# One stream of 32 attention tiles instead of a loop over pairs of batches; norm's scaling on ScalarE; the experts' second bias on VectorE

**Profiler page.** The page is one execution under the profiler, slowest core; times in us unless marked ns, Lnnn a source line. Parts: engine busy times, 40 slices in busy tenths (PEclk is TensorE's granted clock), DMA queues, the critical chain, the costliest instruction groups (busy, mean ns, idle before and its releaser), DMA issues.

```text
span 692.5 us, 14966 instructions
## 1 busy us (share of the span) xinstructions
PE 596.7 (86%) x3797; PEld 497.5 (72%) x3798; DVE 350.3 (51%) x1039; ACT 270.2 (39%) x638; POOL 156.4 (23%) x210
## 2 busy tenths in 40 slices
PE   4999988899548998889950789999999999999992
PEld 3667765577426776557840679999999999999991
DVE  5547854677625785467764224343443443443431
ACT  0444643444214454344420234435345344344340
POOL 1301122210370112221037011221221211211211
PEclk9899999999759999999975799999999999999997
DMA  9999970000220000000053572122222222222221
GB/s 226 340 335 335 345 278 0 1 1 1 85 103 1 1 1 1 0 1 1 1 177 130 182 237 38 31 38 39 31 38 38 31 39 38 31 44 32 32 30 15
DMA packets 49029, 57.60 MB, mean 83 GB/s; under 512 B 3168, under 2 KB 45664, under 8 KB 48992
## 3 DMA queue, kind: packets, MB, share of 16 engines
q1 hardware_dynamic: 41136, 47.57, 22.4%
q0 software_dynamic: 7152, 9.38, 8.5%
q10 hardware_dynamic: 704, 0.19, 0.1%
HBM read 27.54 MB, written 29.57 MB: 82 GB/s over the span
## 4 chain that ended last, share of the span: by engine, by line
PE 58%; DVE 16%; issue 10%; DMA 7%; POOL 5%; ACT 1%; DVEq 1%; SPq 1%; POOLq 0%; ACTq 0%
PE ps_w L919 18%; PE ps_p L908 9%; PE ps_s L908 9%; DVE smax L1051 5%; DMA experts<-in_w 2%; POOL routed_rows L552 2%; PE ps_o L811 2%; PE ps_p L850 2%; PE ps_s L787 2%; POOL rstd L531 2%; PE ps_w L764 2%; PE ps_t L751 2%; PE ps_o L764 2%; DMA x<-in_x 2%; PE ps_p L801 2%
## 5 line engine op out<-in xcount | busy, mean ns | idle before, releaser
L919 PE MATMUL ps_w<-experts,probsT 128*128 x624 | 141.4, 380 | 0.0
L919 PEld LDWEIGHTS ps_w<-experts,probsT 128*128 128x128 f32 x624 | 115.5, 190 | 14.8
L565 POOL DMA_INDIRECT out_x<-onorm,slot_tok x39 | 65.5, 1679 | 239.1 <-DVEq L1235 239.1
L1215 DVE COPY x<-experts 128x512 f32 x156 | 64.5, 454 | 47.7 <-PE ps_s L908 29.7
L908 PEld LDWEIGHTS ps_s<-oT,x 128*128 128x128 f32 x624 | 77.3, 195 | 4.1 <-ACT probsT L683 1.3
L908 PE MATMUL ps_s<-oT,x 128*128 128x128 f32 x624 | 77.9, 279 | 1.6 <-ACT oT L672 1.6
L615 ACT ACTIVATE probs<-experts 128x512 f32<-128x512 f32 x64 | 40.3, 630 | 99.3 <-DVE experts L1054 99.3
L908 PE MATMUL ps_p<-oT,x 128*128 128x128 f32 x624 | 76.7, 277 | 0.0
L908 PEld LDWEIGHTS ps_p<-oT,x 128*128 128x128 f32 x624 | 73.6, 194 | 0.0
L672 ACT ACTIVATE oT<-ps_t 128x256 f32<-128x256 f32 x39 | 15.0, 385 | 146.4 <-PE ps_t L894 146.4
L529 POOL TENSOR_SCALAR veps<-mv 128x1 f32<-128x1 f32 x48 | 12.8, 266 | 248.7 <-DVE mv L1030 210.0
(11 more groups left out here) (173 smaller groups left out, 758.5 us busy)
## 6 DMA issues: line engine op xcount, KB each, us to landing
routed_rows<-empty SPq DMA_DIRECT2D x1, 17550.0 KB, 69.2
experts<-in_w SPq DMA_DIRECT2D x16, 1024.0 KB, 11.1
xn<-routed_rows SPq DMA_DIRECT2D x39, 130.0 KB, 2.1
x<-in_x SPq DMA_DIRECT2D x2, 1024.0 KB, 11.2
out_x<-x SPq DMA_DIRECT2D x2, 1024.0 KB, 4.9
experts<-in_mats SPq DMA_DIRECT2D x1, 1536.0 KB, 14.1
experts<-in_mats SPq DMA_DIRECT2D x1, 768.0 KB, 8.0
out_x<-onorm,slot_tok POOLq DMA_INDIRECT x39, 3.9
```

Of the source, the lines that this page charges most:

```text
L565: pool.indirect_dma_start(out=out, out_offset=bass.IndirectOffsetOnAxis(ap=slot_tok[:, 0:1], axis=0), in_=ysb[:, :], in_offset=None, compu ...
L919: pe.matmul(ps_w[:, 0:D], hidT[:, k, :], experts[:, bass.ds(e * EW + (C * FF + k * D), D)], start=False, stop=(k == KF - 1)).then_inc(y_pa ...
L1215: dve.tensor_copy(w1s[:, :, at:at + QK * P], frm[:, :, at:at + QK * P]).then_inc(w1_ready, 1)
```

**Old kernel.**

| | before |
|---|---|
| median of 3 runs | 694.12 us (693.36 to 694.16) |
| the profiled execution | 694.64 us, span in the trace 692.5 us |
| PE (TensorE) busy | 596.7 us, 86% |
| DVE (VectorE) busy | 350.3 us, 51% |
| ACT (ScalarE) busy | 270.2 us, 39% |
| POOL (GpSimd) busy | 156.4 us, 23% |
| mean granted TensorE clock | 0.945 of full |
| chain that ended last | PE 58%, DVE 16%, issue 10%, DMA 7%, POOL 5% |

**Computes.**

```python
x = x + attention0(layernorm(x), ctx, tau, delta)        # softmax((q k^T * tau + delta)/4) v, then Wo
n = layernorm(x); prev = n shifted by one row
x = x + sigmoid((mu_r*n + (1-mu_r)*prev) @ W_r.T) * (relu((mu_k*n + (1-mu_k)*prev) @ W_k.T)**2 @ W_v.T)
x = x + attention1(layernorm(x), ctx, tau, delta)
# mixture of experts, T = 2048 rows, 256 -> 1024 -> 256
probs = softmax(xf @ Wr + br); topw, topi = top_k(probs, 2); topw = softmax(topw)
h = gelu(einsum('td,edf->etf', xf, W1) + b1)
x = x + einsum('etd,te->td', einsum('efd,..->etd', h, W2) + b2, comb)   # comb holds topw at topi
```

**Change tried.** The loop over pairs is gone: `ORDER` is now one list for all four batches. 32 attention tiles (8 blocks of four, layer 1 of batch 0 before layer 0 of batch 3) form one pipeline that is drained once. Every other stage (keys, values, norms, transposes, queries, the gated network, routing) is put by hand in a place before or behind the values of some tile. All of these stages write to a ring of two PSUM banks, in the order of the list. The masked keys of all batches are written once, by VectorE straight from PSUM, instead of by GpSimd for each batch. The row `delta` goes into the scores from two halves of 64 partitions. The scaling of the norm is an ACTIVATE with scale and bias on ScalarE, for which GpSimd makes `-mean*rstd` with two more operations. In the experts stage the second bias is added by VectorE from a copy that all partitions hold, and its matmul is gone. Three experts instead of four are loaded at the start; the other five go in at points near the end of the stream.

```diff
+BLOCKS = [(0, 0), (0, 1), (0, 2), (1, 0), (0, 3), (1, 1), (1, 2), (1, 3)]
+LAST = len(BLOCKS) * JT - 1
...
-    out.extend(norms(0, 0) + turns(0, 0) + [("queries", 0, 0), ("keys", 0, 0), ("keys", 0, 1)] + norms(0, 1) + turns(0, 1))
-    attention(0, [("queries", 0, 1)],
...
+    out.extend([("stats0", 0), ("rstd0", 0)] + both("keys", 0) + norms(0, 0) + both("turn", 0, 0) + both("query", 0, 0))
+    out.extend(vals(0, 0) + [("scores", 0), ("shift", 0), ("stats0", 1), ("exp", 0)])
+    for n in range(LAST + 1):
+        if n < LAST:
+            out.extend([("scores", n + 1), ("shift", n + 1)])
+        out.append(("turn_probs", n))
+        if n:
+            out.append(("turn_out", n - 1))
+        if n < LAST:
+            out.append(("exp", n + 1))
+        out.extend(fill[n, 0])
+        out.append(("values", n))
+        if n:
+            out.append(("project", n - 1))
+        out.extend(fill[n, 1])
...
+    route(0, (16, 1), (18, 0), (18, 1), (19, 0), (19, 1), (20, 0), (20, 1))
+    route(1, (25, 1), (26, 0), (27, 0), (27, 1), (28, 0), (28, 1), (29, 0))
+    route(2, (28, 1), (29, 1), (30, 0), (30, 1), (31, 0), (31, 1), (31, 1))
...
+                    pe.matmul(ps_s[:, f * 512:(f + 1) * 512].rearrange("p (h s) -> p h s", h=G), quarter[rows, :],
+                              rows3[rows, DELTA + b * S:DELTA + (b + 1) * S].unsqueeze(1).to_broadcast([HALF, G, S]),
+                              start=True, stop=False)
...
-                    dve.tensor_scalar(xn[:, t, 0:D], tile_of(t), mean, scale, ALU.subtract, ALU.mult).then_inc(xn_ready.sem, 1)
...
+                act.activation(xn[:, t, 0:D], tile_of(t), ACT.Identity, bias=shift_[:, t:t + 1],
+                               scale=rstd[:, t:t + 1]).then_inc(xn_ready, 1)
...
+                step(pool.tensor_scalar(veps[:, at], var, 1.0, EPS, ALU.mult, ALU.add))
+                step(pool.tensor_tensor(rstd[:, at], veps[:, at], half, ALU.pow))
+                step(pool.tensor_scalar(shift_[:, at], mean, -1.0, None, ALU.mult))
+                pool.tensor_tensor(shift_[:, at], shift_[:, at], rstd[:, at], ALU.mult).then_inc(done, 1)
...
-                pe.matmul(ps_w[:, 0:D], ones[:, :], rows3[:, bass.ds(e * D + B2, D)], start=True, stop=False)
                 for k in range(KF):
                     pe.wait_ge(gelu_done, KF * s + (k + 1))
                     pe.matmul(ps_w[:, 0:D], hidT[:, k, :], experts[:, bass.ds(e * EW + (C * FF + k * D), D)],
-                              start=False, stop=(k == KF - 1)).then_inc(y_part, 1)
+                              start=(k == 0), stop=(k == KF - 1)).then_inc(y_part, 1)
...
-                dve.tensor_scalar(ysb[:, :], ps_w[:, 0:D], column(slot_w, s, 2), None, ALU.mult).then_inc(ps_y_free, 1)
+                dve.tensor_tensor(ysum[:, :], ps_w[:, 0:D], b2_rows[:, bass.ds(e * D, D)], ALU.add).then_inc(ps_y_free, 1)
                 dve.wait_ge(ps_y_free, s + 2)
-                dve.sem_inc(tok_out, 1)
+                dve.tensor_scalar(ysb[:, :], ysum[:, :], column(slot_w, s, 2), None, ALU.mult).then_inc(tok_out, 1)
...
+            load_expert(sp, EARLY)
+            write_out(B - 2)
+            sp.wait_ge(s_done, 2 * (LAST + 1))
+            load_expert(sp, EARLY + 2)
+            load_expert(sp, EARLY + 4)
+            write_out(B - 1)
+            load_expert(sp, EARLY + 1)
+            for h in range(2):
+                sp.wait_ge(ring_done, RING["logits", B - 1, h] + 1)
+            load_expert(sp, EARLY + 3)
```

More of the change, by code:

```diff
@@ L33 @@
 G = H // C
+GH = G // 2
+HALF = P // 2
 PAIRS = H // 2
 VW = 2 * (E + 1)
-GH = G // 2
-HALF = P // 2
 X, FF = 8, 1024
@@ L71, with block_of, first_tile @@
 COLS = TAU + B
+BLOCKS = [(0, 0), (0, 1), (0, 2), (1, 0), (0, 3), (1, 1), (1, 2), (1, 3)]
+LAST = len(BLOCKS) * JT - 1
+def block_of(n):
+    return BLOCKS[n // JT] + (n % JT,)
+def first_tile(l, b):
+    return BLOCKS.index((l, b)) * JT
 def order_of_stages():
     out = []
[L80 to L110, removed]
@@ L118, in order_of_stages @@
[L118 to L122, removed]
@@ L123, in order_of_stages, with both, vals, norms @@
[L123 to L126, removed]
+    def both(stage, *which):
+        return [(stage, *which, 0), (stage, *which, 1)]
+    def vals(l, *batches):
+        return [("vals", l, b) for b in batches]
+    def norms(k, b, tiles=range(JT)):
+        return [("norm", k, b, j) for j in tiles]
@@ new lines, in gated, with mixed, put @@
+    def gated(b, h):
+        return [("gated", b, h)]
+    def mixed(b, w):
+        return [("before", b, w), ("mix", b, w)]
+    fill = {(n, at): [] for n in range(LAST + 3) for at in (0, 1)}
+    def put(n, at, *stages):
+        for s in stages:
+            fill[n, at].extend(s if isinstance(s, list) else [s])
+    for n in range(LAST + 1):
+        l, b, j = block_of(n)
+        put(n + 2, 0, ("norm", 2 * l + 1, b, j))
+    put(0, 0, vals(0, 1), [("rstd0", 1)], norms(0, 1))
+    put(0, 1, both("turn", 0, 1))
@@ L134 @@
-ADDED = {}
+assert len(set(ORDER)) == len(ORDER)
+NTH = {}
 for s in ORDER:
[L136 to L151, removed]
+    NTH[s] = sum(x[0] == s[0] for x in NTH)
+RING_READS = {"keys": B, "vals": 2, "turn": 1, "turn_out": 1, "query": 1, "key": 1, "gate": 1, "value": 2, "logits": 1, "ranks": 1}
@@ new lines @@
+RING = {s: n for n, s in enumerate(x for x in ORDER if x[0] in RING_READS)}
+RING_FREE = {s: sum(RING_READS[x[0]] for x in RING if RING[x] < n and RING[x] % 2 == n % 2) for s, n in RING.items()}
+for s, n in RING.items():
+    if s[0] == "value":
+        assert ORDER.index(("gated",) + s[1:]) < min(ORDER.index(x) for x in RING if RING[x] >= n + 2)
+ADDED, MEANS = {}, {}
+for s in ORDER:
+    if s[0] == "project":
+        ADDED[s] = max(ADDED.values(), default=0) + 1
+        l, b, j = block_of(s[1])
+        MEANS[2 * l + 1, b, j] = len(MEANS) + 1
+    elif s[0] == "gated":
+        ADDED[s] = max(ADDED.values(), default=0) + 2
+        for m in range(2):
+            MEANS[2, s[1], 2 * s[2] + m] = len(MEANS) + 1
+    elif s[0] == "stats0":
+        for j in range(JT):
+            MEANS[0, s[1], j] = len(MEANS) + 1
@@ L154, in build @@
+NORMED = {s[1:]: n + 1 for n, s in enumerate(x for x in ORDER if x[0] == "norm" and x[1] > 0)}
 def build(nc, x_in, ctx_in, mats_in, cols_in, vecs_in, w1_in, w2_in, wr_in, out):
@@ L245, in build @@
         count = sb("count", [P, X])
-        where_ = sb("where", [P, 2, TILES], U32)
+        where_ = sb("where", [P, 2, NT], U32)
         vecs = sb("vecs", [P, VECW])
@@ L347, in build @@
+        ranks_out = sem("ranks_out")
+        lsub_done = sem("lsub_done")
+        lexp_done = sem("lexp_done")
+        gap_done = sem("gap_done")
+        gexp_done = sem("gexp_done")
+        chosen_done = sem("chosen_done")
+        packed_done = sem("packed_done")
+        scattered = [sem(f"scattered{b}") for b in range(B)]
         xout = sem("xout")
@@ L578, in _, with ringed, vals @@
             act.dma_start(out[B * L:B * L + P, :], empty[:, 0:D]).then_inc(xout, 16)
-            act.wait_ge(pre_step, 3)
-            for m in range(PRE_VALS):
-                act.wait_ge(pre_mm, PRE_KEYS + m + 1)
+            act.dma_start(b2_rows[:, :], vecs_in[B2:B2 + X * D].unsqueeze(0).to_broadcast([P, X * D])).then_inc(ld_b2, 16)
+            act.wait_ge(ld_small, 16)
+            act.wait_ge(const_ready, 5)
+            def ringed(*stage):
+                n = RING[stage]
+                act.wait_ge(ring_done, n + 1)
+                return ring[n % 2], ring_read[n % 2]
+            def vals(l, b):
+                if NTH["vals", l, b] == 0:
+                    act.wait_ge(vbd_ready, 3)
+                bank, read = ringed("vals", l, b)
+                m = l * B + b
                 for q in range(2):
@@ new lines, in before, with key @@
+            def before(b, w):
+                last = RING["turn", 1, b, 1]
+                act.wait_ge(ring_read[last % 2], RING_FREE["turn", 1, b, 1] + 1)
+                for c in range(C):
+                    act.activation(mixed(w, b, c), xnT[:, b, c, 0:L], ACT.Copy,
+                                   scale=omu[:, 2 * (1 - w) + c:2 * (1 - w) + c + 1]).then_inc(prev_done, 1)
+            def key(b, c):
+                bank, read = ringed("key", b, c)
+                if c == 0:
+                    act.wait_ge(mix_done, C * (max(NTH["mix", b, 0], NTH["mix", b, 1]) + 1))
+                act.activation(kact(b, c), bank[:, :], ACT.Relu).then_inc(read, 1)
@@ new lines, in square, with gate @@
+            def square(b):
+                for c in range(C):
+                    last = RING["key", b, c]
+                    act.wait_ge(ring_read[last % 2], RING_FREE["key", b, c] + 1)
+                    act.activation(kact(b, c), kact(b, c), ACT.Square).then_inc(kact_done, 1)
+            def gate(b, h):
+                bank, read = ringed("gate", b, h)
+                act.activation(gate_of(b, h), bank[:, :], ACT.Tanh, scale=0.5).then_inc(read, 1)
+                act.sem_inc(passed, 1)
```

(144 more changed lines are left out.)

989 lines of the change are left out of this document (422 added, 567 removed).

**After the run.** The kernel now needs 3.8% more time.

The changed kernel took 719.75 us (median of 4 runs, 717.21 to 724.24) against 693.74 us: ratio 1.0382, 95% interval 1.0324 to 1.0440. It is 26 us slower, and 41 us faster was forecast. The profiled execution took 718.04 us, its span is 716.3 us, the mean granted TensorE clock is 0.899 where it was 0.945.

The account below looks back on a forecast made before the run. TensorE was taken to bound the kernel nearly everywhere, losing time where a pass ends and routing runs alone. Terms 23 + 2 + 10 + 4 + 2 = 41 us, 694 - 41 = 653 us, between 640 and 670.

Parts of the forecast that it names:

- One stream takes away the seam between the passes, 23 us: Between the passes, with routing of batches 0 to 2 beside independent attention tiles, TensorE's lost time disappears: 23 us counted.
- 4 us of low clock: Between 170 and 225 us, granted clocks of 0.91, 0.50 and 0.88 cost TensorE's busy time about 4 us more.
- The wait at the very end, 2 us: TensorE's 20.3 us wait for the first gathered rows stays; later experts' loads now run under it: 2 us counted.
- The bias matmul out of the experts' part, 10 us: In the experts stage TensorE is spared 39 x 273 ns = 10.7 us, VectorE having room for the add: 10 us counted.
- The delta rows in two halves, 4 us: In the scores, delta rows in halves of 64 partitions may run side by side: 4 of 19.5 us counted.
- Norms on ScalarE, a gain of 2 us: Norms leaving VectorE shorten some of TensorE's 18.5 us wait; with idle time in the middle of a pass, 2 us.
- The way to the other side: Late fillers hold up ScalarE's exp and TensorE: 1.5 us in each of 32 tiles, 48 us, giving 701 us; slower 0.04.

**Why the prediction was wrong.**

The forecast was 653 us, 41 us faster; measured were 719.75 us, 26 us slower. The main cause is the order of the list: routing was laid between attention tiles so that engines which take their lists in order stood behind it. Two blocks of scatters on GpSimd made TensorE wait 11.4 and 14.4 us. Logits placed right behind the transposed tiles that they read made it wait six times more, 10.1 us in all and 4.6 us at the longest. Behind such waits TensorE ran at half its clock. With the same work and only these two placements mended, the kernel took 679.9 us, 40 us less than as changed and 14 us less than before.

**One stream takes away the seam between the passes, 23 us: this step failed.** The step said that the place between the passes, where routing ran alone, disappears, because the routing of batches 0 to 2 lies beside attention tiles that don't depend on it. By their data they don't. By the order on the engines they do: on GpSimd a batch's eight scatters stand ahead of the next norms, the engine waited 11.57 us at the first of them for the places and then spent 10.1 us on issuing eight, the norms came after, and TensorE, ScalarE and VectorE ran dry. The seam did go, but TensorE's idle time ahead of the experts' part grew from 79.0 to 97.3 us. With the scatters of two batches issued two at a time in later places, and those of the third behind the last norm, it is 78.5 us and the kernel takes 703.0 us. The trace of before had the price: in its chain of waits each of these issues holds GpSimd for 0.96 us and the next comes 0.30 us later. I counted them at the end of the kernel only, and not in the middle, where they were put. Even with both placements mended the idle time is 72.1 us, only 7 us under the 79.0 us of before, so most of the 23 us never came.

**The clock was priced for the seam that goes, and not for the waits that come: the second failure, and the larger.** The forecast took 4 us of low clock away with the seam and put the clock's cost behind new waits at nothing. The low clock cost about 10 us in the part ahead of the experts before and 38 us after. That waits make it low is shown by adding nothing but waits to the kernel before: two of 3.1 us cost 15 us, two of 7.1 us cost 20 us, and the same 16 matmuls went from 1.97 to 3.62 us. It is borne out from the other side: with the logits moved away from the transposed tiles the idle time fell by 5.3 us, the kernel by 14.5 us, and the mean granted clock rose from 0.894 to 0.899 in the executions of the changed kernel to 0.906 to 0.913. The two repairs together give some 8 us more than one by one, and in the traces this lies in the clock. That with either left out the waits that remain keep the clock down for the work around them is my reading of it; no run shows it. The page "TensorE: Matmul & The Clock Gate" of the Trainium skill describes in its section "HAM oscillation — how this bites in real kernels" a kernel with a wait for a DMA between its bursts of matmuls, in which every burst behind such a wait starts at the slow clock. The trace agrees, with the 3.62 us behind a wait for GpSimd of 3.24 us; but not behind every wait, since one of 1.74 us at 108.7 us in the kernel before left the clock at 1.00.

**The wait at the very end, 2 us: right.** It went from 20.3 to 18.0 us. Shortly ahead of it stood the new one of 14.4 us, from the scatters of batch 2.

**The bias matmul out of the experts' part, 10 us: right in kind, too large.** The experts' part went from 308.2 to 302.0 us, 6.2 us. I had taken the 273 ns that the profile calls one such matmul's duration for the time that goes with it. Matmuls overlap: in the steady part the mean time from one slot's store to the next fell from 7.35 to 7.24 us, some 0.1 us for a slot and 4 us for 39. Where the other 2 us come from wasn't taken apart.

**The delta rows in two halves, 4 us: about right.** Their busy time fell from 19.5 to 14.0 us, although one matmul takes as long as before (387 against 379 ns at the median): two take 0.39 us together at full clock where they took 0.59 us. The page "TensorE: Matmul & The Clock Gate" of the Trainium skill says in its section "Part 3: Packing small matmuls — row/col tiling" that matmuls on separate row groups of the array run at the same time. The trace agrees, with the 0.39 us. No run has this part alone, so what it gave in time isn't shown.

**Norms on ScalarE, a gain of 2 us: not seen, and too small to matter.** With the scaling back on VectorE the kernel took 717.3 us, 2 us less than as changed, within the noise. TensorE's waits for norms were 18.5 us before and 17.7 us after. Who does the scaling hardly matters while the power that it needs comes late from GpSimd.

**The way to the other side** was named, fillers that come late and hold up the engines over a ring of two banks, but as 1.5 us in each of 32 tiles, and I gave slower a chance of 0.04. It is not spread: most tiles run at full rate, and the loss lies in a handful of places that can be read from the list.

What stays open: in the changed kernel the clock stays at 0.50 from 340 to 365 us although TensorE is busy for 24.31 of the 25 us and waits only 0.7 us. With the norms' scaling on VectorE and nearly the same waits there, one execution had the clock back after some 5 us and took 707 us, where three others took 717 us; with the logits moved the long stretch is gone. So it is no fixed price of the waits, and what holds the clock down isn't shown. Even the repaired kernel stays 27 us above the 653 us of the forecast: its clock costs 24.8 us ahead of the experts where it cost 9.6 us before. It wasn't tried whether its last waits of 4 us can be placed away. Of the 17 us of TensorE's time at full clock that went away (295.4 to 278.7 us), the forecast held only the 4 us of the delta rows, and these explain about 5.5; the rest wasn't taken apart.

**What to carry to other kernels.**

Before laying a stage between others, walk each engine's list alone: what stands behind the new stage there, how long does the engine wait at it and work on it, and who needs what comes after. Scatters that a slow engine issues are split up or put where nothing waits behind them, and a reader is never placed right behind the write that another engine must first copy. Price a new wait of TensorE of a few us at its length and some us of slow clock behind it: here waits of 3.1 us cost about 7.5 us each and waits of 7.1 us about 10 us each.

**What the runs showed of the hardware.**

- A wait of TensorE of 3.24 us (65.1 to 68.4 us), in a stretch that had run at a granted clock of 1.00 for 10 us and more, is followed by 0.50 from 70 to 75 us, 0.57 from 75 to 80 us, and 1.00 after that. I had expected no effect of so short a wait.
- A longer wait costs no more clock than a short one: the two of 7.1 us cost 6 us beyond their own length, the two of 3.1 us 9 us beyond theirs, and the difference between the two is within the noise.
- The clock can stay at 0.50 for 25 us with TensorE busy 97% of that time, and in an execution of the kernel with the norms' scaling on VectorE, with the same matmuls in the same order and nearly the same waits, it came back after some 5 us.
- GpSimd is held 0.96 us by the issue of one scatter of 128 rows, with 0.30 us to the next, so eight take 10.1 us in which it does nothing else.
